# Two mixtures of experts: four loop rounds written out as 16 units, and key projections one step earlier

### Which function is being tuned?

```python
# x: 1024 tokens of 128 numbers (16 batches of 64), six blocks, each x = x + block(layernorm(x))
def layer0_ffn(x):                       # 8 experts, top 2
    w, selected = top_k(x @ gate, 2); tok_w = onehot(selected) * softmax(w)
    for e in range(8):
        hid = silu(x @ w1[e]) * (x @ w3[e])       # 128 -> 512
        out += tok_w[:, e] * (hid @ w2[e])        # 512 -> 128
def layer1_xattn(x, ctx, mask):          # 16 heads of 8, 1601 keys a batch, then self attention and a gelu layer
    k, v = ctx @ ck_w + ck_b, ctx @ cv_w + cv_b
    probs = softmax(q @ k.T / sqrt(8) + mask)
    ...
def layer1_ffn(x):                       # 8 experts, top 2
    for e in range(8):
        out += router_w[:, e] * (relu(x @ W1[e] + b1[e]) @ W2[e] + b2[e])
```

### What does the change do?

The loops of both mixtures, on every engine, are replaced by straight code over 16 units of (expert, half), so the order `h` 0, `h` 1, `y` of the unit before, `h` 2, `h` 3 runs across all experts, and weights of expert e + 2 are loaded once `y` of expert e's second half is done. The gate columns are read from `tok_w`, `wcol` is gone, and VectorE's four additions of a unit are no longer tied one by one. In `e1` chunk c goes to bank c, of four, where it went to bank 0 or 2. In the slots k0 and k1 move from steps 7 and 8 to 6 and 7, and the third maximum, in bank 7, moves from step 6 to step 8.

```diff
-        JT = [(j, t) for j in range(2) for t in range(2)]
+        UNITS_ET = [(e, t) for e in range(EXPERTS) for t in range(2)]
...
         EXPERT_STEPS = []
-        for n in range(len(JT)):
+        for n in range(len(UNITS_ET)):
             EXPERT_STEPS += [("h", n, 0), ("h", n, 1)] + ([("y", n - 1, None)] if n else []) + [("h", n, 2), ("h", n, 3)]
-        EXPERT_STEPS.append(("y", len(JT) - 1, None))
+        EXPERT_STEPS.append(("y", len(UNITS_ET) - 1, None))
...
-            for j in range(2):
-                moe_load(name, srcs, j, j)
-            with sp.Fori(0, EXPERTS // 2 - 1) as i:
-                for j in range(2):
-                    at(sp, name + "_p", f"y{j}1", i)
-                    moe_load(name, srcs, 2 * i + 2 + j, j)
+            for e in range(EXPERTS):
+                if e >= 2:
+                    at(sp, name + "_p", f"y{e - 2}1")
+                moe_load(name, srcs, e, e % 2)
...
-                    if c >= 2:
-                        at(T, used, step_name("h", n, c - 2), i)
+                    if not gated:
+                        if n:
+                            at(T, used, step_name("h", n - 1, c))
+                    elif c >= 2:
+                        at(T, used, step_name("h", n, c - 2))
                     elif n:
-                        at(T, used, step_name("h", n - 1, c + 2), i)
-                    elif c == 0 and not isinstance(i, int):
-
-                        at(T, name + "_v", "w1", i)
+                        at(T, used, step_name("h", n - 1, c + 2))
...
-                        o = bank(2 * (c % 2) + k)
+                        o = bank(2 * (c % 2) + k if gated else c)
...
-                at(T, used, step_name("h", n, 3), i)
-                if n == 0 and isinstance(i, int):
-
-                    at(T, name + "_v", "w1", i)
+                at(T, used, step_name("h", n, 3))
...
-            for j in range(2):
-                vdone(V.tensor_copy(wcol[:, j, :].unsqueeze(2), tok_w[:, :, bass.ds(2 * i + j, 1)]), name + "_v", f"w{j}", i)
-            first()
...
-                at(V, name + "_p", step_name("y", n, None), i)
+                at(V, name + "_p", step_name("y", n, None))
+                if n >= 2:
+                    V.wait_ge(P[name + "_q"], 3 * (n - 1))
+                    at(V, name + "_v", step_name("y", n - 2, None))
                 for q in range(4):
                     last = V.scalar_tensor_tensor(x[:, 4 * t + q, :],
                                                   PS[:, 512 * (4 + t) + q * 128:512 * (4 + t) + (q + 1) * 128],
-                                                  wcol[:, j, 4 * t + q:4 * t + q + 1], x[:, 4 * t + q, :],
+                                                  tok_w[:, 4 * t + q, e:e + 1], x[:, 4 * t + q, :],
                                                   ALU.mult, ALU.add)
                     if q < 3:
-                        link(last)
+                        last.then_inc(P[name + "_q"], 1)
...
-            with pe.Fori(0, EXPERTS // 2) as i:
-                moe_tensor("e0", True, i)
-            pe.wait_ge(P["e0_v"].sem, 4 * P["e0_v"].n)
+            moe_tensor("e0", True)
+            pe.wait_ge(P["e0_v"].sem, P["e0_v"].n)
...
-            moe_tensor("e1", False, 0, {(0, 3): weights_transposed, (1, 1): biases_weighted})
-            with pe.Fori(0, EXPERTS // 2 - 1) as i:
-                moe_tensor("e1", False, i + 1)
+            moe_tensor("e1", False, {(0, 3): weights_transposed, (1, 1): biases_weighted})
...
-                         (6, (0, 1, 7)), (7, (0, 1)), (8, (0, 1)), (9, (0, 1, 7)), (10, (0,))):
+                         (6, (0, 1)), (7, (0, 1)), (8, (0, 1, 7)), (9, (0, 1, 7)), (10, (0,))):
...
-        SIDE = {1: "sum", 2: "v0", 3: "v1", 4: "v2", 5: "v3", 7: "k0", 8: "k1", 11: "k2", 12: "k3"}
-        IN_BANK7 = ["m4", "sum", "v0", "v1", "v2", "v3", "m17", "k0", "k1", "m24", "nm", "k2", "k3"]
-        assert [f"m{m}" for m, (k, bk, _) in enumerate(UNITS) if bk == 7] == ["m4", "m17", "m24"]
+        SIDE = {1: "sum", 2: "v0", 3: "v1", 4: "v2", 5: "v3", 6: "k0", 7: "k1", 11: "k2", 12: "k3"}
+        IN_BANK7 = ["m4", "sum", "v0", "v1", "v2", "v3", "k0", "k1", "m21", "m24", "nm", "k2", "k3"]
+        assert [f"m{m}" for m, (k, bk, _) in enumerate(UNITS) if bk == 7] == ["m4", "m21", "m24"]
```

More of the change, by code:

```diff
@@ L183, in build @@
         one = consts[:, C_ONE:C_ONE + 1]
-        wcol = sb("wcol", [128, 2, PAIRS])
         top8 = sb("top8", [128, PAIRS, 8])
@@ L248, in vdone @@
             at(nc.vector, name, step, i)
[L250 to L256, removed]
         def apart():
@@ L544, in build @@
         CH = range(FC)
-        JT = [(j, t) for j in range(2) for t in range(2)]
+        UNITS_ET = [(e, t) for e in range(EXPERTS) for t in range(2)]
         EXPERT_STEPS = []
-        for n in range(len(JT)):
+        for n in range(len(UNITS_ET)):
             EXPERT_STEPS += [("h", n, 0), ("h", n, 1)] + ([("y", n - 1, None)] if n else []) + [("h", n, 2), ("h", n, 3)]
-        EXPERT_STEPS.append(("y", len(JT) - 1, None))
+        EXPERT_STEPS.append(("y", len(UNITS_ET) - 1, None))
         def step_name(kind, n, c):
-            return "%s%d%d" % (kind, *JT[n]) + ("" if c is None else str(c))
+            return "%s%d%d" % (kind, *UNITS_ET[n]) + ("" if c is None else str(c))
         def moe_progress(name, gated):
@@ L559, in moe_progress, with moe_gpsimd @@
             progress(name + "_a", [step_name(*step) for step in EXPERT_STEPS if step[0] == "h"])
-            progress(name + "_v", ["w0", "w1"] + [step_name(*step) for step in EXPERT_STEPS if gated or step[0] == "y"])
+            progress(name + "_v", [step_name(*step) for step in EXPERT_STEPS if gated or step[0] == "y"])
             progress(name + "_x", ["hi", "lo"])
-            progress(name + "_g", [f"{w}{part}{j}" for j in range(2) for w in (("w1", "w3") if gated else ("w1",))
+            progress(name + "_g", [f"{w}{part}{e}" for e in range(EXPERTS) for w in (("w1", "w3") if gated else ("w1",))
                                    for part in ("hi", "lo")])
             P[name + "_w"] = [sem(name + f"_weights{j}") for j in range(2)]
-        def moe_gpsimd(name, gated, i):
-            for j in range(2):
-                G.wait_ge(P[name + "_w"][j], 48 * i + 48)
+            P[name + "_q"] = sem(name + "_added")
+        def moe_gpsimd(name, gated):
+            for e in range(EXPERTS):
+                j = e % 2
+                G.wait_ge(P[name + "_w"][j], 48 * (e // 2 + 1))
                 for k, w in enumerate((w1, w3) if gated else (w1,)):
                     hi, lo = split_w[j][k]
-                    P[name + "_g"].done(G.tensor_tensor(hi, w[:, j, :], one.broadcast_to([128, FF]), ALU.mult), f"w{2 * k + 1}hi{j}")
-                    at(G, name + "_g", f"w{2 * k + 1}hi{j}", i)
-                    P[name + "_g"].done(G.tensor_tensor(lo, w[:, j, :], hi, ALU.subtract), f"w{2 * k + 1}lo{j}")
+                    P[name + "_g"].done(G.tensor_tensor(hi, w[:, j, :], one.broadcast_to([128, FF]), ALU.mult), f"w{2 * k + 1}hi{e}")
+                    at(G, name + "_g", f"w{2 * k + 1}hi{e}")
+                    P[name + "_g"].done(G.tensor_tensor(lo, w[:, j, :], hi, ALU.subtract), f"w{2 * k + 1}lo{e}")
         def split_tokens(name, r):
@@ L588, in dma @@
                 nc.sync.dma_start(dst, src).then_inc(ld, 16)
-            dma(w1[:, j, :], W1[bass.ds(e, 1), :, :].rearrange("e h f -> (e h) f"))
-            dma(w2[:, j, :, :], W2[bass.ds(e, 1), :, :].rearrange("e (c p) n -> p (e c) n", p=128))
+            dma(w1[:, j, :], W1[e])
+            dma(w2[:, j, :, :], W2[e].rearrange("(c p) n -> p c n", p=128))
             if W3 is not None:
-                dma(w3[:, j, :], W3[bass.ds(e, 1), :, :].rearrange("e h f -> (e h) f"))
+                dma(w3[:, j, :], W3[e])
@@ L594, in moe_load @@
             else:
-                dma(b1[:, j, :], B1[bass.ds(e, 1), :].rearrange("e (c p) -> p (e c)", p=128))
+                dma(b1[:, j, :], B1[e].rearrange("(c p) -> p c", p=128))
         def moe_sync(sp, name, srcs):
-            for j in range(2):
-                moe_load(name, srcs, j, j)
-            with sp.Fori(0, EXPERTS // 2 - 1) as i:
-                for j in range(2):
-                    at(sp, name + "_p", f"y{j}1", i)
-                    moe_load(name, srcs, 2 * i + 2 + j, j)
@@ L606, in moe_tensor @@
-        def moe_tensor(name, gated, i, beside={}):
+            for e in range(EXPERTS):
+                if e >= 2:
+                    at(sp, name + "_p", f"y{e - 2}1")
+                moe_load(name, srcs, e, e % 2)
+        def moe_tensor(name, gated, beside={}):
             used = name + ("_v" if gated else "_a")
             for kind, n, c in EXPERT_STEPS:
-                j, t = JT[n]
+                e, t = UNITS_ET[n]
+                j = e % 2
                 if kind == "h":
-                    if c >= 2:
-                        at(T, used, step_name("h", n, c - 2), i)
+                    if not gated:
```

(66 more changed lines are left out.)

### Where does the old version spend its time?

One profiled execution on the slowest core, in us unless ns is written; L12 is line 12 of the kernel. 1 busy time (PEld: TensorE's weight loads), 2 busy tenths in 40 slices (PEclk: granted clock), 3 DMA queues, 4 the chain that ended last, 5 costly groups with the idle time before them and its releaser, 6 DMA issues.

```text
span 1299.2 us, 24638 instructions
## 1 busy us (share of the span) xinstructions
PE 1044.6 (80%) x9486; PEld 767.6 (59%) x9486; DVE 664.2 (51%) x1318; ACT 498.5 (38%) x657; POOL 345.9 (27%) x360
## 2 busy tenths in 40 slices
PE   5998674998892799999999999999767524748888
PEld 3676453877771366666666666666535312537777
DVE  3445656343343555566666666666175477663111
ACT  1442261222221155555655555555524102302333
POOL 1100303112202534444444444444140013020110
PEclk9998885999997789999999999999987867759999
DMA  7584010010202444444444444433000000101110
GB/s 243 176 309 195 1 49 0 25 48 24 99 0 48 105 110 118 102 111 111 117 110 110 110 110 104 111 97 79 2 1 2 0 0 1 33 0 34 33 32 16
DMA packets 54241, 96.81 MB, mean 75 GB/s; under 512 B 15704, under 2 KB 31856, under 8 KB 54176
## 3 DMA queue, kind: packets, MB, share of 16 engines
q1 hardware_dynamic: 54176, 95.90, 26.8%
HBM read 40.97 MB, written 13.84 MB: 42 GB/s over the span
## 4 chain that ended last, share of the span: by engine, by line
PE 47%; issue 19%; DVE 12%; POOL 12%; ACT 4%; DMA 2%; SPq 2%; POOLq 0%; DVEq 0%; ACTq 0%
PE PS L270 42%; POOL kl L1048 4%; POOL kh L1046 3%; PE PS L1222 2%; DVE u_all L283 2%; DMA KS<-kl 2%; POOL QB L1031 1%; PE PS L362 1%; PE PS L300 1%; POOL rstd_all L289 1%; PE PS L1255 1%; DVE x L672 1%; SPq L890 1%; ACT work_area L412 1%; DVE stats_all L275 1%
## 5 line engine op out<-in xcount | busy, mean ns | idle before, releaser
L1601 DVE TENSOR_REDUCE mx<-PS 128x1 f32<-128x512 f32 (+2 forms) x416 | 257.2, 666 | 183.4 <-PE PS L270 182.4
L1185 ACT ACTIVATE PT<-PS 128x1024 f32<-128x1024 f32 (+1 forms) x208 | 210.6, 1021 | 64.4 <-PE PS L270 63.0
L270 PE MATMUL PS<-QB,QS 128*128 128x512 f32 x576 | 162.6, 431 | 23.1 <-DVE wcol L660 21.7
L270 PE MATMUL PS<-QB,KS 128*128 128x256 f32 (+1 forms) x832 | 162.4, 321 | 0.4 <-DMA QB<-nml 0.3
L270 PE MATMUL PS<-KS,QM 128*128 128x512 f32 (+1 forms) x512 | 145.6, 385 | 21.1 <-DMA KS<-kl 19.8
L270 PEld LDWEIGHTS PS<-QB,QS 128*128 128x128 f32 x576 | 111.1, 204 | 62.3 <-issue 26.7
L270 PEld LDWEIGHTS PS<-QB,KS 128*128 128x128 f32 (+1 forms) x832 | 116.2, 188 | 36.5 <-issue 25.0
L672 DVE SCALAR_TENSOR_TENSOR x<-PS,wcol,x 128x128 f32<-128x128 f32 x128 | 44.9, 351 | 139.6 <-PE PS L270 136.2
L270 PEld LDWEIGHTS PS<-KS,QM 128*128 128x128 f32 x512 | 80.1, 194 | 42.1 <-issue 30.1
L270 PEld LDWEIGHTS PS<-expert_area,work_area 128*128 128x128 f32 (+2 forms) x1000 | 79.1, 174 | 25.9 <-ACT work_area L415 12.3
L270 PE MATMUL PS<-expert_area,work_area 128*128 128x128 f32 (+3 forms) x1000 | 82.4, 258 | 12.9 <-DVE work_area L667 5.9
(11 more groups left out here) (254 smaller groups left out, 1534.4 us busy)
## 6 DMA issues: line engine op xcount, KB each, us to landing
KS<-kh SPq DMA_DIRECT2D x128, 128.0 KB, 2.4
ctxT<-context_transposed SPq DMA_DIRECT2D x16, 800.5 KB, 4.3
context_transposed<-transposed SPq DMA_DIRECT2D x14, 800.5 KB, 10.2
KS<-kh SPq DMA_DIRECT2D x128, 72.1 KB, 2.1
KS<-kl SPq DMA_DIRECT2D x64, 128.0 KB, 2.4
context<-in_ctx SPq DMA_DIRECT2D x8, 768.0 KB
expert_area<-in_L_ffn_experts_w SPq DMA_DIRECT2D x24, 256.0 KB, 3.0
KS<-kl SPq DMA_DIRECT2D x64, 72.1 KB, 2.1
```

The costliest lines, as they stand in the source:

```text
L270: return T.matmul(o, l, r, start=start, stop=stop, **k)
L1185: P["exp_a"].done(S.activation(PT[0:rows, par, :], PS[0:rows, 1024 + 1024 * par:2048 + 1024 * par], ACT.Exp), f"e{k}")
L1601: P["max_v"].done(V.reduce_max(mx[:, p:p + len(parts), c:c + 1], bank(bk, cw * len(parts)).rearrange("q (p k) -> q p k", k=cw), AX), f"m{m}")
```

### How fast was the old version?

| what | us |
|---|---|
| time, median of 3 runs | 1298.47 (1297.81 to 1303.3) |
| the profiled execution: its time, its span | 1301.03, 1299.2 |
| TensorE matmul busy in the span | 1044.6 (80%) |
| `e0`: TensorE's first matmul of rounds 1 to 4 | 217.72, 262.46, 306.60, 350.70 |
| `e1`: TensorE's first matmul of rounds 1 to 4 | 1165.66, 1201.06, 1233.21, 1265.40 |
| window 400 to 930 (slots): TensorE, VectorE, ScalarE, GpSimd busy | 483.65, 303.08, 283.08, 220.52 |

### What did the forecast say?

TensorE was taken to set the pace in all three stretches, with only its waits to win: 18 + 3 + 16 + 14 = 51 us off 1298.5 gives 1247 us. It predicted 1248 us, range 1239 to 1263.

### What happened to the run time?

Run time went down by 4.9%.

The changed kernel takes 1235.6 us (median of 4, 1234.71 to 1237.19) against 1298.64 us: ratio 0.9509 with a 95% interval of 0.9484 to 0.9534. The profiled executions' spans differ by 65.0 us.

| stretch, us | before | after | difference | forecast |
|---|---|---|---|---|
| up to layer 0's experts (code unchanged) | 206.44 | 204.87 | -1.6 | 0 |
| layer 0's experts | 196.64 | 172.06 | -24.6 | -21 |
| slots, and the norm behind them | 552.17 | 532.88 | -19.3 | -14 |
| from there to layer 1's experts (unchanged) | 204.44 | 205.01 | +0.6 | 0 |
| layer 1's experts to the end | 139.51 | 119.38 | -20.1 | -16 |

A forecast was written before the change was run, and what follows sets the result against it.

The forecast's parts named there:

- the premise that only the waits in which TensorE stands can be won: All three stretches: TensorE sets the pace and no matrix product is removed, so only its waits count; 51 us in sum.
- Seams of the loops: Both layers' experts: straight code fills three seams per layer, saving 18 us in layer 0 and 16 us in layer 1.
- Entry of layer 0's experts: Start of layer 0's experts: the 5.7 us wait goes, but only the first two products move ahead of routing; 3 us.
- Four banks: Layer 1's experts: four banks add nearly nothing, as waits inside a round are 0.15 us.
- Slots: Slots: keys starting one step earlier remove nearly all of 19.8 us of TensorE's wait for stacked keys; 14 us after give-back.
- What the two steps with six maxima give back: Slots, crowded steps 8 and 9: they return part of the 19.8 us wait for stacked keys, leaving 14 us won.
- Weights in time: Layer 0's experts: next weights are loaded and split about 9 us after buffer release, 12 us are there; no new wait.
- Starved instruction streams: Straight code of 16 units: over 1.6 us lost in each of 32 units, about 1305 us; called unlikely, slower 0.01.

### Why was the prediction right in its direction and wrong in its size?

The main cause of the measured 63 us is that TensorE, which sets the pace, no longer stands still at the loops' seams, at the routing and for the stacked keys, and that its products beside those waits became shorter as well: of the 65 us between the two spans 43 are idle time and 22 are busy time, for the same products.

The step that failed is the premise that only the waits in which TensorE stands can be won, with their size read from the idle time before its products or, at the entry, from products at full speed. By it the slots were put at 14 us, four banks in layer 1 at nothing and the entry at 3 us. The runs showed 20.4, 4 and 4.5 to 5.3 us. The term that was read from the period of a loop round came out right. The range's lower end, 1239 us, was missed by 3.4 us.

- **Seams of the loops, forecast 18 + 16 us: right in size.** They were sized by comparing a loop round of four units with four units inside a round, which holds whatever a seam costs: a round of layer 0 took 44.2 us and four units now take 37.8, which over three seams is 19 us; for layer 1 it is 32.2 against 26.9 with two banks, 16 us over three seams. What was not seen is a part of the price: with the last product of every fourth unit again standing alone, in straight code, the kernel took 1253.2 us, only 18 us over the changed one, and with 1.14 us more idle time at each seam 1267.8 us. Half of a seam is the order of work and its short wait, the other half a longer wait (the gate copies and the tied additions) and what it does to TensorE's clock: 36 products took 10.60 us at a mean granted clock of 0.84 (of 2.4 GHz) behind 2.76 us of idle time, and 9.03 us at 1.00 behind 1.26 us. The Trainium skill ("TensorE: Matmul & The Clock Gate", section "HAM oscillation — how this bites in real kernels") tells of a kernel in which a wait of about 3 to 5 us in every round lets each round start at the half clock; the trace agrees on the fall (0.50 from 264 to 266 us, behind the seam that ended at 262.46), but waits of 2.76 us, and of 2.40 us without a loop, were enough for it here.
- **Entry of layer 0's experts, forecast 3 us: 4.5 to 5.3.** The term took the two first products that move ahead of the routing at full speed, 12 matmuls in about 3 us. TensorE had a granted clock of 0.50 there, and the 12 take 5.47 us, all of it now inside time that was idle: behind the routing 24 matmuls in 6.13 us are left, where 36 took 11.33 (10.55 and 10.61 in two other kernels with the old entry). Putting only the wait back cost 4.1 us in that stretch.
- **Four banks, forecast "nearly nothing", since the waits inside a round were 0.15 us: 4 us.** With two banks put back, a unit went from 6.37 to 6.72 us, layer 1's experts from 119.4 to 123.4 us. The 0.15 us is the idle time before a product. The weight loads waited 0.52 and 0.18 us for ScalarE's copies, in a unit of the kernel before and in every unit with two banks put back, and not in the same place with four banks; the 12 matmuls then take 3.05 us instead of 3.39.
- **Slots, forecast 14 us of 19.8 us of wait for the stacked keys: 20.4.** The mechanism was right (with the slots' change alone the kernel took 20 us less), and the idle time before the products did shrink by 14.7 us. But a wait also keeps the next weights from being loaded ahead and delays the pair behind it: at fourteen places 12.7 us of idle time before the products were 16.2 us of time, and the idle time before the weight loads, 16.1 us, said so. Behind the longest of these waits the granted clock fell too (0.75 over the next 6.8 us), which happens nowhere in the slots in full swing of the kernel after.
- **What the two steps with six maxima give back: nothing.** TensorE's wait for VectorE's maxima stayed at 0.6 us. The forecast had this part upside down: with the third maximum left in its step and the keys alone moved up, only 6 us were won, because the first key projection of a batch then waited 0.94 to 1.15 us for that maximum's bank, slot after slot (14.7 us in all). Moving the maximum is what makes room.
- **Weights in time: right.** About 9 us were needed of 12; layer 0 shows no wait, layer 1 one of 0.65 us.
- **Starved instruction streams, the way to a slower kernel, did not happen:** layer 0's straight units take 9.45 us (before 9.52), and in a loop-free kernel with a 2.40 us seam four units took 43.6 us against 44.2 in the loop. (A cost of 1.6 us in each of 32 units would only have cancelled the gain, at 1298 us; the 1305 us named for it take 1.8.)

The terms of measured sizes, 19 + 5.3 + 0.4 (a shorter exit of layer 0's experts, 11.23 to 10.84 us) for layer 0, 16 + 4 for layer 1 and 20.4 for the slots, sum to 65 us, the difference of the two spans. The medians differ by 63, and parts whose code is the same scatter by up to 3 us.

### What carries over to other kernels?

Size a seam by the period of a round against the steady unit inside it, not by the wait that the profile names. Where a wait has to be priced by a row, read the idle time before the weight loads as well as that before the products: in the slots it had the price to 0.1 us in 16, and with two banks it was the only row that showed a wait. Even so a row is not always the price: of 0.70 us before the weight loads 0.35 reached the unit. When a loop round ends in a product with nothing beside it, look at the clock of the stretch behind it, as a little over two microseconds of idle time cost up to 1.6 us more there in layer 0. And before work moves to an earlier step, ask what holds its buffer there, and move that too.

### What did the runs show of the hardware that was not expected?

- The granted clock fell behind an idle stretch as short as 2.40 us, in a stream of products otherwise at 1.00: 0.84 over the next 10.5 us in layer 0, 0.71 over 5.75 us in layer 1. In the slots it fell once behind a wait of 2.10 us. But it does not always fall: of three like seams in layer 1 with the same 2.40 us, one kept its clock and did its 18 products in 4.44 us, the others took 5.96 and 5.98. With the loops kept, 2.48 to 2.63 us of idle time at six seams of layer 1 in two runs let it fall at three (6.35 to 6.41 us for 18 products) and not at the other three (5.15 us).
- With two banks TensorE's weight loads waited 0.52 and 0.18 us for ScalarE's copies in every unit, while the row of the products in the same stretch showed no wait.
- The branch and counter work of five engines' loops cost TensorE no more than 0.6 us in a round of 44 us.
